# Leaky ReLU as one ScalarE function, attention vectors folded in eight stages, W0 loaded whole, four pairs in a new order

## The chip, the cores and the metric

The kernel runs on the 8 NeuronCores of one Trainium2 chip. Each core has a matrix engine (TensorE, PE), a vector engine (VectorE, DVE), an activation engine (ScalarE, ACT), a general one (GpSimd, POOL) and a sync engine (SyncE, SP) that issues DMAs. The engines run their own instruction lists in order and meet at semaphores. Every core works on its own eighth of the batch with the same program. The metric is the device time of the slowest core, in microseconds.

## What is computed

`x` is 64 graphs of 128 nodes with 256 features, in float32; `adj` is one 128 by 128 adjacency for all. Four layers follow, each as `x = layernorm(x + layer(x))`:

```python
# L0: graph attention, one head, slope 0.2
Wh = x @ W;  e = (Wh @ a_src)[:, None] + (Wh @ a_dst)[None, :]
e = where(e >= 0, e, 0.2 * e);  out = softmax(mask(e)) @ Wh
# L1: masked attention, 8 heads of 32, projections Wq Wk Wv Wo with biases
# L2: graph attention with 4 heads (slope 0.01, elu), then one output head over
#     the 1024 joined features (slope 0.01, elu), then relu(out@w1+b1)@w2+b2 + out, layernorm
# L3: deg * (x @ Wi + b) + adj @ (x @ Wj)
```

The two scores of a graph-attention layer, `Wh @ a`, are computed as `x @ (W @ a)`: the products `W @ a` ("folding" the attention vectors) are done once on VectorE and stand as extra columns behind the weight.

## The kernel before

A core has 8 graphs and treats them as four **pairs** (G = 2), numbered 0 to 3. A stage of a pair is written `name.pair`: `wh_0.2` is the first graph's product with W0 in pair 2. The tables in `ORDER` give for each engine the sequence of all stages of all pairs; nothing else schedules the work. A pair owns two PSUM banks. The stages are, in order of a pair's life: `wh_0`, `wh_1` (x @ W0), `wc` (only pair 0: the score columns afterwards), `g0a` (mask and scores into PSUM on TensorE), `g0b` (leaky ReLU and row minimum), `g0c` (softmax exponentials), `pt0`, `av0` (attention times values), `n0`, `n0b` (layernorm), `x1T` (transposes), `q`, `k`, `v`, then twice four heads: `s0`, `s1` (scores), `e0` to `e3` (exponentials on ScalarE, reciprocal on VectorE, scaling on GpSimd), `p0` to `p3` (transposes), `o`, `wo`, `n1`, `x2T`, `er`, `g2a` to `g2d`, `gx`, `hT0` to `hT3` (the four-head layer), `wh3`, `g3a` to `g3c`, `pt3`, `av3`, `o3T`, `f1`, `f2`, `n2`, `n3`, `x3T`, `mj`, `mi`, `am`, `n4`, and the store.

Scores are kept negated, so the leaky ReLU is a minimum of z and slope·z. ScalarE writes slope·z into `m` (`g0b`, `g2b`, `g3b`, all through the helper in line 337), VectorE takes the minimum with z from PSUM (line 584 for `g2b`, line 592 for `g0b` and `g3b`), and then reduces it to the row minimum (lines 586 and 595).

Folding: `W0_` (line 512 through `product`) makes 4 products of W0; `Wout_` makes 16 of `WOUT` in one piece and a scaled third column (line 579); `Wa_` makes 16 of `WH` in one piece. `att_h` and `att_out` lie in memory that pairs 3 and 2 use later, so `x1T.2` and `x1T.3` wait on ScalarE for `Wouta_ok` and `Wa_ok`.

Loads: SyncE issues, in this order, `xt.0`, `adj`, `adj_t`, `xt.1`, `xn.0`, `wqkvo` (1 MB), `xn.1`, `rowsb` (0.64 MB), `xt.2`, `xn.2`, `xt.3`, `xn.3`, `wout`, `att_out`, `wh_w`, `att_h`, `wffn`. ScalarE issues W0 (256 rows of 1 KB in memory, since the tile has three more columns), `att0` and `colsb`. `wh_0` and `wh_1` of a pair wait for its `xt`. A float32 matmul stands in the trace as two records, so a product of 256 columns with two row chunks is four.

Of the kernel before, what the change touches and what calls it, by code (L numbers as in the profile page):

```python
# [15 lines left out]
P = 128  # L16
D = 256
C = D // P
G = 2
# [24 lines left out]
        p2.3 p3.3 x2T.2 gx0.1 o.3 gx1.1 wo.3 hT0.1 hT1.1 er.2 x2T.3 hT2.1 hT3.1 g2a0.2 g3a.0 er.3 g2a1.2 wh3_0.1 wh3_1.1
        g2d0.2 g2d1.2 g2a0.3 gx0.2 pt3.0 gx1.2 g3a.1 av3.0 hT0.2 hT1.2 o3T.0 g2a1.3 hT2.2 hT3.2 pt3.1 f1.0 av3.1 wh3_0.2
        wh3_1.2 g2d0.3 g2d1.3 f2.0 gx0.3 gx1.3 g3a.2 o3T.1 hT0.3 hT1.3 pt3.2 f1.1 hT2.3 hT3.3 f2.1 av3.2 wh3_0.3 wh3_1.3 o3T.2
        g3a.3 f1.2 x3T.0 f2.2 pt3.3 av3.3 mj.0 mi.0 o3T.3 am.0 f1.3 x3T.1 x3T.2 f2.3 mj.1 mi.1 am.1 mj.2 mi.2 x3T.3 am.2 mj.3
# [7 lines left out]
        hT2.1 hT3.1 g2b0.2 er.3 g2b1.2 g2c0.2 g2c1.2 g3b.0 g3c.0 gx0.2 pt3.0 gx1.2 av3.0 hT0.2 g3b.1 hT1.2 g3c.1 g2b0.3 pt3.1
        hT2.2 hT3.2 g2b1.3 av3.1 g2c0.3 g2c1.3 f2.0 gx0.3 gx1.3 g3b.2 hT0.3 g3c.2 pt3.2 hT1.3 n2.0 n2b.0 hT2.3 hT3.3 f2.1 n2.1
        av3.2 n3.0 n2b.1 n3.1 n3b.0 n3b.1 g3b.3 g3c.3 pt3.3 f2.2 n2.2 av3.3 n2b.2 n3.2 n3b.2 mi.0 am.0 f2.3 n2.3 n4.0 n2b.3
        n3.3 mi.1 n4b.0 n3b.3 am.1 n4.1 mi.2 am.2 n4.2 n4b.1 mi.3 am.3 n4.3 n4b.2 n4b.3""",
    "ACT": """
        wh_0.0 wh_1.0 wc.0 g0b.0 wh_0.1 wh_1.1 g0c.0 g0b.1 g0c.1 wh_0.2 wh_1.2 wh_0.3 wh_1.3 g0b.2 x1T.0 g0b.3 q.0 g0c.2 g0c.3  # L60
        v.0 x1T.1 q.1 e0.0 v.1 e1.0 e0.1 e1.1 e2.0 e3.0 x1T.2 e2.1 e3.1 q.2 o.0 x1T.3 v.2 q.3 x2T.0 e0.2 er.0 e1.2 g2b0.0
        g2b1.0 o.1 g2c0.0 g2c1.0 v.3 g2d0.0 g2d1.0 e2.2 gx0.0 e3.2 gx1.0 e0.3 e1.3 x2T.1 er.1 hT0.0 hT1.0 g2b0.1 o.2 g2b1.1
        g2c0.1 hT2.0 hT3.0 g2c1.1 g2d0.1 e2.3 e3.3 g2d1.1 wh3_0.0 wh3_1.0 gx0.1 x2T.2 o.3 gx1.1 hT0.1 hT1.1 x2T.3 er.2 hT2.1
        hT3.1 g2b0.2 er.3 g2b1.2 g2c0.2 g3b.0 g2c1.2 g3c.0 wh3_0.1 wh3_1.1 g2d0.2 g2d1.2 gx0.2 gx1.2 av3.0 hT0.2 g3b.1 hT1.2
        g2b0.3 g3c.1 g2b1.3 o3T.0 hT2.2 hT3.2 av3.1 g2c0.3 g2c1.3 f1.0 g2d0.3 wh3_0.2 wh3_1.2 g2d1.3 gx0.3 gx1.3 g3b.2 o3T.1
        g3c.2 hT0.3 hT1.3 f1.1 hT2.3 hT3.3 av3.2 wh3_0.3 wh3_1.3 o3T.2 g3b.3 f1.2 x3T.0 g3c.3 av3.3 mj.0 o3T.3 f1.3 x3T.1 mj.1
        x3T.2 mj.2 x3T.3 mj.3""",
    "POOL": """
# [1022 lines left out]
```

## Time and profile before

| | |
|---|---|
| median of 3 runs | 229.72 us (228.56 to 229.73) |
| the profiled execution | 228.66 us |
| its slowest core's span | 226.9 us (core 7; the others 222.9 to 226.8) |
| PE, DVE, ACT, POOL busy | 207.1, 142.8, 113.4, 59.4 us |
| read from memory by a core | 8.92 MB |

The span is from a core's first to its last instruction; the execution's own time is 1.8 us longer. Busy time says how full an engine is; the waits view says what an engine stood idle for; the timeline gives single stretches. The granted clock (PEclk) is a share of TensorE's full 2.4 GHz, and 0.50 is 1.2 GHz.

### The profile page before, as it was taken

The page shows a single profiled execution, that of the slowest core. Times are in us where ns is not written, and L with a number is a line of the kernel's source. Part 1 is how long each engine was busy: PE and PEld are TensorE (multiplying, and loading weights), DVE is VectorE, ACT ScalarE, POOL GpSimd, SP SyncE. Part 2 cuts the span into 40 slices and gives each one's busy share as a digit, 9 for nine tenths or more (in the row PEclk, how much of TensorE's full clock was granted, in tenths as well). Part 3 has the DMA queues.
Part 4 walks back from the last instruction along what each step waited for, and adds up shares of the span by engine and source line. Part 5 has one row for each costly group of instructions (what it writes and reads, how often), then busy time and mean ns, then how long its engine had stood idle before and what let it go on. Part 6 is the DMA issues. An engine that isn't in the chain of part 4 may idle for free.

```text
span 226.9 us, 3421 instructions; the slowest of 8 cores (222.9 to 226.9 us)
## 1 busy us (share of the span) xinstructions
PE 207.1 (91%) x1192; PEld 166.9 (74%) x1192; DVE 142.8 (63%) x413; ACT 113.4 (50%) x374; POOL 59.4 (26%) x91
## 2 busy tenths in 40 slices
PE   0798999778989999999999999999999999999980
PEld 0476878556868867888868886888858887788860
DVE  0446899699985884387226551477035794676974
ACT  2126462756436968698245575497537524332110
POOL 8000430355135336414401031001200141211331
PEclk9999999889999999999999999999999999999997
DMA  5899950000000000000000000000000000000112
GB/s 115 267 331 313 326 222 3 0 3 0 0 3 3 0 4 0 0 3 0 0 0 3 0 0 0 3 1 1 0 0 3 0 0 0 0 3 0 46 46 94
DMA packets 5521, 10.18 MB, mean 45 GB/s; under 512 B 512, under 2 KB 4096, under 8 KB 4992
## 3 DMA queue, kind: packets, MB, share of 16 engines
q1 hardware_dynamic: 4944, 9.44, 12.6%
q10 hardware_dynamic: 560, 0.53, 1.2%
q8 instruction: 9, 0.15, 0.2%
q14 instruction: 8, 0.07, 0.1%
HBM read 8.92 MB, written 1.05 MB: 44 GB/s over the span
## 4 chain that ended last, share of the span: by engine, by line
PE 76%; DVE 16%; DMA 3%; ACT 2%; issue 1%; POOLq 0%; ACTq 0%; DVEq 0%; POOL 0%
PE ps L804 17%; PE ps L791 15%; PE ps L978 12%; PE ps L955 6%; DVE scrap L512 6%; DMA att<-in_att_rows 3%; PE ps L886 3%; PE ps L896 3%; PE ps L786 2%; PE ps L945 2%; PE ps L995 2%; PE ps L849 2%; PE ps L1037 2%; PE ps L925 2%; PE ps L937 1%
## 5 line engine op out<-in xcount | busy, mean ns | idle before, releaser
L804 PE MATMUL ps<-hT,wh_w 128*128 128x256 f32 x128 | 29.5, 381 | 0.0
L978 PE MATMUL ps<-wout,hT 128*128 128x259 f32 x128 | 28.8, 382 | 0.0
L978 PEld LDWEIGHTS ps<-wout,hT 128*128 128x128 f32 x128 | 24.1, 190 | 3.7
L312 POOL TENSOR_TENSOR n_ve<-n_mv,eps_t 128x2 f32<-128x2 f32 x20 | 4.4, 221 | 83.6 <-DVE n_mv L604 83.6
L804 PEld LDWEIGHTS ps<-hT,wh_w 128*128 128x128 f32 x128 | 23.8, 190 | 3.3 <-issue 0.2
L342 ACT ACTIVATE m<-m,top 128x128 f32<-128x128 f32 x48 | 18.6, 392 | 4.3 <-DVE top L595 3.9
L321 POOL TENSOR_TENSOR m<-m,top 128x512 f32<-128x512 f32 x8 | 8.3, 1039 | 43.1 <-DVE top L692 43.1
L791 PE MATMUL ps<-w,xt 128*128 128x259 f32 (+2 forms) x40 | 12.3, 457 | 7.3 <-DMA w<-in_weights 6.8
L704 DVE SCALAR_TENSOR_TENSOR hT<-he,ps 128x512 f32<-128x512 f32 x16 | 11.0, 685 | 9.1 <-ACT he L337 8.8
L791 PEld LDWEIGHTS ps<-w,xt 128*128 128x128 f32 x40 | 9.4, 265 | 9.4 <-DMA w<-in_weights 6.7
L804 PE MATMUL ps<-x1T,wqkvo 128*128 128x256 f32 x64 | 15.1, 384 | 0.6 <-ACT x1T L337 0.6
L337 ACT ACTIVATE wh<-ps 128x259 f32<-128x259 f32 (+2 forms) x17 | 6.1, 373 | 19.0 <-PE ps L791 12.7
L955 PE MATMUL ps<-p,x2n 128*128 128x512 f32 x32 | 15.4, 609 | 0.0
L314 POOL TENSOR_TENSOR n_rs<-n_ve,pow_t 128x2 f32<-128x2 f32 x20 | 14.9, 746 | 1.6
L791 PE MATMUL ps<-wffn,cT 128*128 128x256 f32 x64 | 15.2, 380 | 0.0
L397 ACT ACTIVATE sm_a<-ps,s1min 128x128 f32<-128x128 f32 x32 | 11.3, 371 | 6.5 <-DVE s1min L654 6.4
L666 DVE COPY pT<-ps 128x512 f32<-128x512 f32 x16 | 10.4, 680 | 5.4 <-PE ps L896 5.4
L804 PEld LDWEIGHTS ps<-x1T,wqkvo 128*128 128x128 f32 x64 | 11.7, 190 | 2.7 <-ACT x1T L337 1.0
L337 ACT ACTIVATE he<-ps 128x512 f32<-128x512 f32 x16 | 9.5, 592 | 8.3 <-PE ps L804 8.3
L301 POOL TENSOR_TENSOR sm_a<-sm_a,s1rec 128x512 f32<-128x512 f32 x8 | 8.3, 1043 | 19.7 <-DVE s1rec L660 19.7
L698 DVE COPY hT<-ps 128x512 f32<-128x512 f32 x8 | 5.5, 692 | 12.6 <-PE ps L955 12.6
L791 PEld LDWEIGHTS ps<-wffn,cT 128*128 128x128 f32 x64 | 12.1, 190 | 1.9 <-ACT cT L337 0.2
(151 smaller groups left out, 452.1 us busy)
## 6 DMA issues: line engine op xcount, KB each, us to landing
xt<-in_x_t SPq DMA_DIRECT2D x4, 256.0 KB, 10.2
xn<-in_x_n SPq DMA_DIRECT2D x4, 256.0 KB, 11.7
wqkvo<-in_weights SPq DMA_DIRECT2D x1, 1024.0 KB, 12.5
wout<-in_weights SPq DMA_DIRECT2D x1, 1024.0 KB, 11.2
wh_w<-in_weights SPq DMA_DIRECT2D x1, 1024.0 KB, 12.5
att_h<-in_att_rows SPq DMA_DIRECT2D x1, 1024.0 KB, 14.4
wffn<-in_weights SPq DMA_DIRECT2D x1, 1024.0 KB, 16.4
out_x<-xo SPq DMA_DIRECT2D x4, 256.0 KB, 2.2
```

The lines of the kernel that those rows point to most:

```text
L301: nc.gpsimd.tensor_tensor(g.sm[u % 2][:], g.sm[u % 2][:], g.s1rec[:, u % 2].unsqueeze(2).to_broadcast([P, R, P]), ALU.mult).then_inc(S["s_ ...
L314: nc.gpsimd.tensor_tensor(g.rs[:, k], g.ve[:, k], pow_t[:], ALU.pow).then_inc(S[f"n{k}_rs"], 1)
L337: return nc.scalar.activation(dst, src, func, **kw)
L342: made = nc.scalar.activation(m[:, k], m[:, k], ACT.Exp, bias=small(0)[:, k:k + 1], scale=-1.0, accum_out=small(1)[:, k:k + 1])
L397: made = nc.scalar.activation(g.sm[w][:, j], g.bank(w, slice(j * P, (j + 1) * P)), ACT.Exp, bias=g.s1min[:, w, j:j + 1], scale=-1.0, accum ...
L512: V.tensor_tensor_reduce(out=scrap[:, chain[0] % 2], in0=weight_, in1=vector, scale=scale, scalar=0.0, op0=ALU.mult, op1=ALU.add, accum_ou ...
L666: V.tensor_copy(g.pT[u][:].rearrange("p j n -> p (j n)"), g.bank(u % 2)).then_inc(S["p1"], 1)
L704: V.scalar_tensor_tensor(g.hT[:, h].rearrange("p c n -> p (c n)"), g.he[:, h % 2], -1.0, g.bank(h % 2), ALU.add, ALU.max).then_inc(S["h_f" ...
L791: made = T_.matmul(g.bank(bank, slice(off, off + width)), xT[:, c, node(b)], w[:, c, 0:width], start=begin and c == 0, stop=end and c == C ...
L804: made = T_.matmul(g.bank(bank, slice(t * G * P, (t + 1) * G * P)), w[:, c, t * P:(t + 1) * P], xT[:, c], start=c == 0, stop=c == C - 1)
L955: T_.matmul(g.bank(c), g.x2n[:, b, c * P:(c + 1) * P], g.p2[:, b], start=True, stop=True).then_inc(S["g_ps"], 1)
L978: made = T_.matmul(g.bank(b, slice(0, D + 3)), g.hT[:, k // C, k % C, node(b)], WOUT[:, k], start=k == 0, stop=k == H2 * C - 1)
```

## The change

It has six parts. (1) ScalarE computes the leaky ReLU at once, as a parametric ReLU with scale = slope and alpha = 1/slope, so VectorE's minimum goes away and only the row reduction stays. (2) W0 is loaded into a tile of its own (`W0_in`, 128 rows of 2 KB), used from there by pair 0; ScalarE copies it beside the score columns (`W0.0`) for the other pairs; the third score column goes, so widths are 258 for 259. (3) `att0` is issued by SyncE right after `xt.0`; `adj` and `adj_t` by ScalarE after W0. (4) TensorE multiplies zeros (4 products of 256 columns) as soon as GpSimd has cleared `WA`. (5) The 16 products of `WOUT` and of `WH` are cut into four stages each, `att_h` and `att_out` get memory of their own, and the two waits in `x1T` go. (6) All `ORDER` tables are rewritten.

```diff
-        W0 = sb("w0", [P, C, D + 3])
+        W0, W0_in = sb("w0", [P, C, D + 2]), sb("w0_in", [P, C, D])
+        att_h, att_out = sb("att_h", [P, 2 * H2, D]), sb("att_out", [P, 2, D])
...
             load_t(turns[0])
-            sp.dma_start(adj_i, adj).then_inc(S["adj_in"], 16)
-            sp.dma_start(adjt_i, adj_t).then_inc(S["adj_in"], 16)
+            sp.dma_start(att0[:].rearrange("p k d -> p (k d)"), att_rows[:, 0:2 * D]).then_inc(S["att0_in"], 16)
...
+            nc.gpsimd.memset(WA[:], 0.0).then_inc(S["Wa_z"], 1)
             nc.gpsimd.memset(ident[:], 0.0).then_inc(S["ident"], 1)
...
-            act.dma_start(W0[:, :, 0:D], weight("W0", C * D).rearrange("p (c d) -> p c d", c=C)).then_inc(S["W0_in"], 16)
-            act.dma_start(att0[:].rearrange("p k d -> p (k d)"), att_rows[:, 0:2 * D]).then_inc(S["att0_in"], 16)
+            act.dma_start(W0_in[:].rearrange("p c d -> p (c d)"), weight("W0", C * D)).then_inc(S["W0_in"], 16)
+            act.dma_start(adj_i, adj).then_inc(S["adj_in"], 16)
+            act.dma_start(adjt_i, adj_t).then_inc(S["adj_in"], 16)
...
+            def leaky(dst, src, slope, **kw):
+                return copy(dst, src, ACT.Prelu, scale=slope, alpha=1.0 / slope, **kw)
+            def W0_(g):
+                act.wait_ge(S["W0_in"], 16)
+                copy(W0[:, :, 0:D], W0_in[:]).then_inc(S["W0_all"], 1)
...
             def x1T(g):
-                if g.i == 2:
-                    act.wait_ge(S["Wouta_ok"], 1)
-                elif g.i == 3:
-                    act.wait_ge(S["Wa_ok"], 1)
...
-                    copy(g.m2[:, b].rearrange("p h n -> p (h n)"), g.bank(b), scale=SLOPE2).then_inc(S["g2_m"], 1)
+                    leaky(g.m2[:, b].rearrange("p h n -> p (h n)"), g.bank(b), SLOPE2).then_inc(S["g2_m"], 1)
...
-            def least(g, n, z, m, small, count):
+            def least(n, m, small, count):
                 dve.wait_ge(S[n + "_m"], count)
-                V.tensor_tensor(m, m, z, ALU.min).then_inc(S[n + "_l"], 1)
-                dve.wait_ge(S[n + "_l"], count)
                 V.tensor_reduce(small(0), m, AX, ALU.min).then_inc(S[n + "_top"], 1)
...
+            def Wout_(h):
+                def fn(g):
+                    if h == 0:
+                        dve.wait_ge(S["Wout_in"], 32)
+                    for c in range(C):
+                        for k in range(2):
+                            product(WOUT[:, h * C + c, 0:D], att_out[:, k], WOUT[:, h * C + c, D + 1 - k:D + 2 - k], -1.0 if k else -SLOPE2)
...
+            pe.wait_ge(S["Wa_z"], 1)
+            for _ in range(WARM):
+                T_.matmul(ps[:, 2 * NG - 1, 0:D], WA[:, 0], WA[:].rearrange("p c n -> p (c n)"), start=True, stop=True)
```

Of the order two places matter below. The first is VectorE from the end of pair 0's first layernorm to its first scores. Before (`kk` is `k`, `s1min` the row minimum of `s`, the 16 ISA rows of `wout` the fold):

```order
L611 TENSOR_SCALAR xn_1<-xn_1,n_mv,n_rs 128x256 x2
L647 TENSOR_SCALAR kk_0<-ps,colsb 128x256 x2
L512 ISA scrap,wout<-wout,att_out_2 128x256
L512 ISA wout 128x1
L512 ISA scrap,wout<-wout,att_out_2 128x256
L512 ISA wout 128x1
...
L579 TENSOR_SCALAR wout<-wout 128x8
L654 TENSOR_REDUCE s1min<-ps 128x4 x2
L647 TENSOR_SCALAR kk_1<-ps,colsb 128x256 x2
```

After, on the same engine and stretch, with the first four products ahead of `kk_0`:

```order
L517 ISA scrap,wout<-wout,att_out 128x256
L517 ISA wout 128x1
L629 COPY p0_2<-ps 128x256
L649 TENSOR_SCALAR kk_0<-ps,colsb 128x256 x2
...
L636 SCALAR_TENSOR_TENSOR xn_2<-ps,top0,xn_2 128x256 x2
L636 SCALAR_TENSOR_TENSOR xn_3<-ps,top0,xn_3 128x256 x2
...
L656 TENSOR_REDUCE s1min<-ps 128x4 x2
L613 TENSOR_SCALAR xn_2<-xn_2,n_mv,n_rs 128x256 x2
L613 TENSOR_SCALAR xn_3<-xn_3,n_mv,n_rs 128x256 x2
L649 TENSOR_SCALAR kk_1<-ps,colsb 128x256 x2
```

Four products stay ahead of the first `s1min`, twelve go behind `kk_1`, and pairs 2 and 3 finish their first layernorm (`xn_2`, `xn_3`) in this stretch.

The second place is TensorE from the first scores (`kk_0,qq_0`, stage `s0.0`) to the second half of pair 0's heads (`s1.0`). Before:

```order
L886 MATMUL ps<-kk_0,qq_0 128x128 x8
L804 MATMUL ps<-x1T_1,wqkvo 128x256 x8
L791 MATMUL ps<-wqkvo,x1T_1 128x256 x4
L843 MATMUL ps<-ident,m0_3 128x128 x2
L881 MATMUL ps<-mask_r,ident_b 128x512 x2
L886 MATMUL ps<-kk_1,qq_1 128x128 x8
L849 MATMUL ps<-wh_2,p0_2 128x256 x2
L896 MATMUL ps<-ident,sm_a_0 128x128 x4
L896 MATMUL ps<-ident,sm_b_0 128x128 x4
L881 MATMUL ps<-mask_r,ident_b 128x512 x2
L886 MATMUL ps<-kk_0,qq_0 128x128 x8
```

After:

```order
L890 MATMUL ps<-kk_0,qq_0 128x128 x8
L807 MATMUL ps<-x1T_1,wqkvo 128x256 x8
...
L794 MATMUL ps<-wqkvo,x1T_1 128x256 x4
L807 MATMUL ps<-x1T_2,wqkvo 128x256 x4
L885 MATMUL ps<-mask_r,ident_b 128x512 x2
L890 MATMUL ps<-kk_1,qq_1 128x128 x8
L807 MATMUL ps<-x1T_3,wqkvo 128x256 x4
L900 MATMUL ps<-ident,sm_a_0 128x128 x4
L807 MATMUL ps<-x1T_2,wqkvo 128x256 x4
L900 MATMUL ps<-ident,sm_b_0 128x128 x4
L794 MATMUL ps<-wqkvo,x1T_2 128x256 x4
```

The projections of pairs 2 and 3 (`x1T_2`, `x1T_3`) now stand between the scores and the transposes of pair 0, where before little stood between them.

## Rows read from the trace of the kernel before

**Rows 1.** The page of core 7: span, and busy time of each engine.

```profile
span 226.9 us, 3421 instructions; the slowest of 8 cores (222.9 to 226.9 us)
PE 207.1 (91%) x1192; PEld 166.9 (74%) x1192; DVE 142.8 (63%) x413; ACT 113.4 (50%) x374; POOL 59.4 (26%) x91
```

**Rows 2.** Stretches, core 7: us; PE, PEld, DVE, ACT, POOL busy; PEclk, DMA, GB/s.

```profile
80.00:120.00 40.00, 40.00 (x278) 30.58 (x277) 21.59 (x48) 25.17 (x91) 14.21 (x16) 1.00 0.01 1
...
24.00:64.00 40.00, 36.69 (x253) 29.04 (x251) 37.27 (x137) 20.71 (x90) 12.67 (x15) 0.96 0.19 67
...
43.40:46.80 3.40, 2.68 (x11) 1.99 (x9) 2.23 (x5) 2.91 (x16) 0.69 (x1) 0.50 0.00 0
```

**Rows 3.** Timeline, core 7, TensorE: start us, us, line, operation, records [idle before].

```profile
6.75 3.78 PE L791 MATMUL ps<-w,xt 128*128 128x256 f32 x8 [6.75 <-DMA w<-in_weights]
11.10 1.84 PE L791 MATMUL ps<-w,xt 128*128 128x3 f32 x8 [0.56 <-ACT wh L337]
...
20.25 2.79 PE L791 MATMUL ps<-w,xt 128*128 128x259 f32 x12
...
32.96 1.16 PE L886 MATMUL ps<-kk,qq 32*128 32x128 f32 x16
...
219.52 1.03 PE L1037 MATMUL ps<-mj,adj_t 128*128 128x256 f32 x4
```

**Rows 4.** TensorE's waits on core 7: us in total, times, longest us.

```profile
PE ps L791 <- DMA w<-in_weights: 6.8, 1, 6.8
PE ps L881 <- DVE pT L666: 1.6, 2, 0.8
PE ps L881 <- ACT val L337: 1.5, 1, 1.5
PE ps L804 <- ACT x1T L337: 0.6, 1, 0.6
```

**Rows 5.** Timeline, core 3, TensorE, the first 18 us.

```profile
4.93 3.77 PE L791 MATMUL ps<-w,xt 128*128 128x256 f32 x8 [4.93 <-DMA w<-in_weights]
9.27 1.03 PE L791 MATMUL ps<-w,xt 128*128 128x3 f32 x8 [0.56 <-ACT wh L337]
...
17.52 2.87 PE L791 MATMUL ps<-w,xt 128*128 128x259 f32 x12 [1.11 <-DMA xt<-in_x_t]
```

**Rows 6.** Tile xt, core 7: the issues of xt.2 and xt.3, and their landings.

```profile
L230 SPq DMA_DIRECT2D xt<-in_x_t x1: 1092/1092/1092, 7.5 to 7.5; - x1
DMA to landing us min/median/max: 11.6/11.6/11.6
...
L230 SPq DMA_DIRECT2D xt<-in_x_t x1: 769/769/769, 9.4 to 9.4; - x1
DMA to landing us min/median/max: 12.0/12.0/12.0
```

**Rows 7.** Timeline, core 7, VectorE: the first product of W0.

```profile
8.64 0.43 DVE L512 CUSTOM_DVE_ANT_0 scrap<-w,att 128x256 f32<-128x256 f32 x1 [8.64 <-DMA att<-in_att_rows]
```

**Rows 8.** The view of the cores: two of the eight.

```profile
core 3: 223.2 us, clock 0.993
...
core 7: 226.9 us, clock 0.987
```

**Rows 9.** Timeline, core 7, VectorE: the first product of WOUT, and the first `s1min`.

```profile
32.19 0.93 DVE L512 CUSTOM_DVE_ANT_0 scrap<-wout,att_out 128x256 f32<-128x256 f32 x1
...
38.43 1.28 DVE L654 TENSOR_REDUCE s1min<-ps 128x4 f32<-128x512 f32 x2
```

**Rows 10.** VectorE and ScalarE by line, core 7: busy us, mean ns | idle before.

```profile
L584 DVE TENSOR_TENSOR m<-m,ps 128x512 f32<-128x512 f32 x8 | 5.4, 679 | 0.7 <-ACT m L337 0.7
L592 DVE SCALAR_TENSOR_TENSOR m<-ps,wh,m 128x128 f32<-128x128 f32 x16 | 4.8, 341 | 3.5 <-ACT m L337 3.5
...
L337 ACT ACTIVATE m<-ps 128x512 f32<-128x512 f32 x8 | 4.7, 590 | 0.9 <-PE ps L937 0.9
...
L337 ACT ACT_TABLE_LOAD x1 | 1.3, 1283 | 2.3 <-issue 2.3
```

More of the change, by code:

```diff
@@ L44 @@
[L44 to L47, printed above, removed]
+        wh_0.0 wh_1.0 wc.0 g0a.0 wh_0.1 wh_1.1 pt0.0 g0a.1 av0.0 wh_0.2 wh_1.2 wh_0.3 pt0.1 wh_1.3 g0a.2 x1T.0 av0.1 g0a.3 q.0
@@ L55 @@
[L55 to L58, printed above, removed]
-    "ACT": """
[L60 to L67, printed above, removed]
@@ L362, in g0b @@
                 for b in range(G):
[L363 removed]
+                    made = leaky(g.m0[:, b], g.bank(0, node(b)), SLOPE0, bias=g.wh[:, b, D + 1:D + 2])
                 made.then_inc(S["g0_m"], 1)
@@ L452, in fn @@
                     act.wait_ge(S["wh3_ps"], g.pe(f"wh3_{b}"))
-                    copy(g.wh3[:, b], g.bank(b, slice(0, D + 3))).then_inc(S["wh3"], 1)
+                    copy(g.wh3[:, b], g.bank(b, slice(0, D + 2))).then_inc(S["wh3"], 1)
                 return fn
@@ L458, in g3b @@
                 for b in range(G):
-                    made = copy(g.m3[:, b], g.bank(0, node(b)), scale=SLOPE2, bias=g.wh3[:, b, D + 2:D + 3])
+                    made = leaky(g.m3[:, b], g.bank(0, node(b)), SLOPE2, bias=g.wh3[:, b, D + 1:D + 2])
                 made.then_inc(S["g3_m"], 1)
@@ L491, in _ @@
             rounds("ACT", {
-                "wh_0": wh_(0), "wh_1": wh_(1), "wc": wc, "g0b": g0b, "g0c": g0c, "x1T": x1T, "q": q, "v": v,
+                "W0": W0_, "wh_0": wh_(0), "wh_1": wh_(1), "wc": wc, "g0b": g0b, "g0c": g0c, "x1T": x1T, "q": q, "v": v,
                 "e0": probs(0), "e1": probs(1), "e2": probs(2), "e3": probs(3), "o": heads, "x2T": x2T, "er": er,
@@ L573, in Wout_ @@
-            def Wout_(g):
-                dve.wait_ge(S["Wout_in"], 32)
-                for k in range(2):
-                    for c in range(H2 * C):
-                        product(WOUT[:, c, 0:D], att_out[:, k], WOUT[:, c, D + k:D + k + 1], -1.0)
-                dve.wait_ge(S["chain"], chain[0])
-                V.tensor_scalar(WOUT[:, :, D + 2], WOUT[:, :, D], SLOPE2, None, ALU.mult).then_inc(S["Wouta_ok"], 1)
-            def least(g, n, z, m, small, count):
+                    if h < H2 - 1:
+                        return
@@ new lines, in fn @@
+                    dve.wait_ge(S["chain"], chain[0])
+                    dve.wait_ge(S["Wa_z"], 1)
+                    for k in range(2):
+                        for again in range(2):
+                            a = 64 * again + 32 * k
+                            made = V.tensor_copy(WA[:, :, a:a + H2], raw_Wa[:, :, k * H2:(k + 1) * H2])
+                    link(made)
+                    dve.sem_inc(S["Wa_ok"], 1)
+                return fn
+            def Wout_(h):
+                def fn(g):
+                    if h == 0:
+                        dve.wait_ge(S["Wout_in"], 32)
+                    for c in range(C):
+                        for k in range(2):
+                            product(WOUT[:, h * C + c, 0:D], att_out[:, k], WOUT[:, h * C + c, D + 1 - k:D + 2 - k], -1.0 if k else -SLOPE2)
+                    if h == H2 - 1:
+                        dve.wait_ge(S["chain"], chain[0])
+                        dve.sem_inc(S["Wouta_ok"], 1)
+                return fn
@@ L707, in g3b @@
             def g3b(g):
-                least_one(g, "g3", g.bank(0, slice(0, G * P)).rearrange("p (g n) -> p g n", g=G), g.m3, g.wh3[:, :, D:D + 1], lambda j: g.top3[:, j])
+                least("g3", g.m3[:], lambda j: g.top3[:, j], g.all)
             def g3c(g):
@@ L769, in _ @@
             rounds("DVE", {
-                "masks": masks, "W0": W0_, "Wh": Wa_, "Wout": Wout_, "rows": rows_,
+                "masks": masks, "W0": W0_, **{f"Wh{h}": Wa_(h) for h in range(H2)},
+                **{f"Wout{h}": Wout_(h) for h in range(H2)}, "rows": rows_,
                 "g0b": g0b, "g0c": g0c, "pt0": pt0, "av0": av0, "n0": n0, "k": k, "s0": scores(0), "s1": scores(1),
```

104 lines of the change are left out of this document (51 added, 53 removed).

## The prediction

> **What bounds the kernel now.** I read the page first: TensorE is busy 207.1 of 226.9 us, the next engine 142.8 [rows 1]. So the span is TensorE's work, plus the time in which it stands idle, plus what a lower clock adds. The stretch from 80 to 120 us is full, 40.00 of 40.00 [rows 2]. After the last product, which ends at 220.55, there is a tail of 6.3 us that the change leaves alone [rows 3]. Of the 19.8 us of idle time that tail is one part, and 6.8 us until W0 has landed are another [rows 4]. Then, between 24 and 64 us, TensorE is busy 36.69 of 40 and VectorE 37.27: VectorE is nearly the bound there [rows 2]. The waits that end in that stretch are 1.6 for `pT`, 1.5 for `val` and 0.6 for `x1T`, together 3.7 us [rows 4]. The remaining 3.0 us are short waits.
>
> Two places have a low clock. From 43.40 to 46.80 the granted clock is 0.50, 1.2 of 2.4 GHz, soon after TensorE had stood idle for 1.5 us [rows 2, 4]; 2.68 us of products ran at half speed, which costs 2.68 / 2 = 1.3 us. At the start no granted clock below 1 is recorded, but the products show it: the first 8 records take 3.78 us, 0.47 each, 12 later ones of the same kind 2.79, 0.23 each [rows 3]. On core 3 the small products of `wc` take 1.03 us where core 7 needs 1.84 [rows 3, 5]: core 3's clock had risen by then, core 7's had not.
>
> **What the start is worth.** Core 3 is a natural experiment for a start that goes well. W0 landed at 4.93, its clock rose early, and it was ready for `wh_0.2` at 17.52 - 1.11 = 16.41, but had to wait those 1.11 us for `xt.2` [rows 5]. On core 7 `xt.2` lands at 7.5 + 11.6 = 19.1 and `xt.3` at 9.4 + 12.0 = 21.4 [rows 6]. It begins `wh_0.2` at about 20.4 (the group starts at 20.25, overlapping the one before it), and at 0.22 us a record it comes to `wh_0.3`, eight records later, at 22.2 [rows 3]. So whatever the change does ahead of pair 2's and 3's input can bring core 7 no more than 22.2 - 21.4 = 0.8 us, and core 3 next to nothing. That holds for W0 in one piece, for `att0` earlier (VectorE waited for it until 8.64 [rows 7]), for the zero products and for the missing minimum in `g0b`. The bytes ahead of `xt.2` stay the same and SyncE issues one DMA fewer, so I leave the landings where they are. **Term 1: -0.8 us.** Bounds: 0, if `att0` in SyncE's queue pushes them back by as much, and -1.3, if `xt.3` comes half a microsecond earlier.
>
> **What the start may cost.** The faster TensorE gets through the first stages, the longer it stands before `xt.2`. With core 3's pace, 16.41 - 4.93 = 11.5 us from W0, core 7 would be ready at 18.2. The change shortens that pace: the two minima of line 592 (2 x 0.34 = 0.7 [rows 10]) leave the chain, `att0` comes earlier, and 8 records at 0.23 instead of 0.47 save up to 1.9 where `att0` doesn't hide them. Ready between 15 and 18 against 19.1 is 1 to 4 us idle. After 1.5 us of idling core 7's clock fell to 0.50 for 3.4 us [rows 2, 4]; core 3, whose start had a gap of 1.11, kept 0.993 as the mean of its span where core 7 has 0.987 [rows 5, 8]. So on the slowest core a fall is likelier than not, and it costs up to 3.4 / 2 = 1.7 us, since `wh`, `x1T`, `q` and `k` follow densely. **Term 2: +1.2 us**, between 0 and 1.7 and nearer the upper end, as the idle time is longer than the one that brought a fall. The Trainium skill, "TensorE: Matmul & The Clock Gate", section "Why this matters for your kernels", advises products in advance to warm the clock and warns that an idle gap between bursts of matmuls brings it back to half. By that rule the zero products earn something only if no gap follows them, and here two do, one until W0 and one until `xt.2`. The fall at 43.40 agrees with it.
>
> **The middle, 24 to 64 us.** Before, VectorE runs all 16 products of `WOUT` in one piece from 32.19 on, and the first `s1min` comes only at 38.43, though its scores were complete at 32.96 + 1.16 = 34.1 [rows 3, 9]. The exponentials follow `s1min`, `val` is copied among them, and TensorE waits 1.5 us for that and then twice 0.8 for `pT`, because little independent work stands between (the second place of the order above). The change puts 4 products (0.93 + 3 x 0.35 = 2.0 us) ahead of `kk_0` and 12 behind `kk_1`, and gives TensorE `q`, `k` and `v` of pairs 2 and 3 to do meanwhile, 8 records or 1.7 us each. I followed both new lists by hand from `xt.3` on, with the durations of the rows: `s0.0` ends near 36, its `s1min` near 38.6; the 12 products end near 45, `p0.0` is possible near 46.4 and TensorE comes to it at 47. It finds work all the way. But VectorE has hardly a free microsecond in it: 37.27 of 40 before, 8 x 0.34 = 2.7 us less through the minima of `g0b` [rows 2, 10], and some 5 us of `k`, `s0` and `p0` of pairs 2 and 3 moved ahead of the last fold. So I take three quarters of the 3.7 us. **Term 3: -2.8 us**; bounds 0 (VectorE is the bound all through) and -3.7. The wait of `x1T` is the sure part of it, since `att_h` now has its own memory. Without a gap of 1.5 us the clock doesn't fall at 43.4: **term 4: -1.3 us**, bounds 0 and -1.3.
>
> **What I take at nothing.** ScalarE's leaky ReLU stands for the scaled copy one for one. No row shows a parametric ReLU; I take the copy's 590 ns for 128x512, and twice that would be 4.7 us more on an engine busy 113.4 of 226.9, hidden where TensorE is full [rows 1, 10]. Both kernels have one table load, 1.28 us [rows 10], so no switch of tables comes in. VectorE loses 8 x 0.68 = 5.4 us in `g2b` and 4.8 in `g0b` and `g3b` [rows 10]; what lies beyond 64 us is beside a full TensorE and brings nothing on the end. The copy of W0 (0.6 us by the same row) runs while ScalarE would wait for `wc`. One column less, in 152 records of 259, is under 0.1 us. The zero products need 8 x 0.47 = 3.8 us from about 1.2 on, so they are done when W0 lands, 4.93 at the earliest [rows 5]; a few tenths more would be hidden by `xt.2`. The new order beyond 64 us: at its densest place, `g2` of pairs 2 and 3 together, 16 exponentials, at most 0.59 us each or 9.4, stand beside three halves of `wh3`, 48 records or 10.5 us. Between `f2.3` and `x3T.3`, the last long chain, stands one transposition more than before. I expect no new wait over 0.3 us; as bounds I keep -1.0 (short waits go) and +2.
>
> **The sum**, on core 7: -0.8 + 1.2 - 2.8 - 1.3 = -3.7, so a span of 223.2. With the 1.8 us around the span the execution takes 225.0, against its own 228.66. That was a good execution: the median of the runs is 229.72. Falls of the clock differ from run to run, so I place the median of the new kernel 0.6 us, about half of that distance, above the sum: **225.6 us**, 1.8% under 229.72. Core 3 by the same terms is at 223.2 + 1.2 - 2.8 = 221.6; the slow cores still decide.
>
> **Rivals.** First, *better*: the clock stays up and VectorE keeps up: -0.8 - 3.7 - 1.3 = -5.8, which gives 222.9 to 223.5. For it speaks that core 3 stood 1.11 us before `xt.2` and lost nothing; against it, VectorE's load. Second, *the middle stays VectorE's*: of term 3 only 1.2 us come, and the fall of the clock merely moves to the start (+1.7): -0.8 + 1.7 - 1.2 - 1.3 = -1.6, 227.1 to 227.7; with 2 us of new waits beyond 64 us besides, 229.1 to 229.7, no change. Third, *slower*: the clock falls before `xt.2` and stays down as long as on core 7 at the start, some 9 us from 6.75 on, where gaps of about 0.5 us lay between the products [rows 3]; that costs 4.6. Its place is `wh_0.2` to `k.0`, and it decides if TensorE meets further gaps there, waiting for `xt.3` and for VectorE's `rows.0`. The middle is then VectorE's altogether (term 3 at 0): -0.8 + 4.6 - 1.3 = +2.5, 231.2 to 231.8. Against it: from `wh_0.3` on I find no wait in the new lists. Fourth, *the zero products don't raise the clock*: the first 8 real records still take 0.47 us each. That changes the sum only in term 2, which shrinks, as TensorE reaches `xt.2` later: 224.4 to 225.6, inside the forecast.
>
> **Chances.** The forecast with its neighbours, 223.8 to 227.0: 0.50. Better: 0.18. The second rival as a small gain: 0.10; as no change: 0.11. Slower: 0.11. A measurement here tells 0.5%, 1.15 us, from no change. Faster by more than that: 0.78; within it: 0.11; slower: 0.11. The range may leave out 2 in 10: from 222.0 (all at the good end, the short waits gone too) to 230.0 (no change).
>
> **What would show it.** In the new profile: a wait of 1 to 4 us for `xt`; `wh_0.2` starting when `xt.2` lands, near 19 on slow cores and 17.4 on fast ones; PEclk 0.50 somewhere from 17 to 23 and not near 43; the waits for `val` and `x1T` gone and those for `pT` under 1 us; `m` on ScalarE at 0.59 us; VectorE busy near 132 us. The prediction is wrong if `xt.2` lands much earlier (more gain), if TensorE's waits for VectorE in 30 to 64 us stay above 2 us, or if 80 to 200 us shows an idle TensorE.

## The result, and the profile after

The changed kernel takes **223.56 us** in the median of its four executions (222.66, 222.8, 224.31 and 257.4) where the kernel before takes 229.39. In the last of the four, as in some executions of other kernels, the clock was lower on one die; ratios and traces here leave such executions out, and the median of the other three is 222.8. The ratio is 0.9738, 95% interval [0.9676, 0.9799]. The forecast was 225.6, range 222.0 to 230.0. The profiled execution took 222.8 us, and its slowest core is now core 3 with a span of 221.1.

The page of core 3, against [rows 1]:

```profile
span 221.1 us, 3412 instructions; the slowest of 8 cores (216.7 to 221.1 us)
...
PE 206.8 (94%) x1200; PEld 167.9 (76%) x1200; DVE 134.6 (61%) x387; ACT 113.4 (51%) x375; POOL 58.7 (27%) x91
```

TensorE is as busy as before in a span 5.8 us shorter. But 3.8 us of that busy time are the zero products, which do no work and lie where it used to stand idle for W0. Its waits on core 3 (us in total, times, longest us), against [rows 4]:

```profile
PE ps L794 <- DMA xt<-in_x_t: 2.5, 1, 2.5
PE ps L794 <- DMA w_in<-in_weights: 1.7, 1, 1.7
PE ps L1047 <- POOL wa L262: 1.2, 1, 1.2
PE ps L885 <- DVE pT L668: 0.6, 1, 0.6
```

`val` and `x1T` are gone, of `pT` one wait of 0.6 is left, and a new one of 2.5 for `xt.2` stands first. Stretches of core 3, columns as in [rows 2]:

```profile
80.00:120.00 40.00, 39.83 (x256) 31.33 (x255) 20.53 (x47) 28.60 (x87) 12.29 (x14) 1.00 0.00 1
24.00:64.00 40.00, 40.00 (x265) 32.84 (x263) 38.18 (x126) 23.60 (x99) 15.65 (x17) 1.00 0.21 72
20.41:23.82 3.41, 3.41 (x9) 2.63 (x8) 0.00 (x0) 0.39 (x1) 0.00 (x0) 0.50 1.00 313
```

From 24 to 64 us TensorE is busy 40.00 of 40 (36.69 before), although VectorE is fuller than before, 38.18 of 40 for 37.27. The half clock is now at 20.41 instead of 43.40. The timeline of TensorE on core 3, against [rows 3]:

```profile
1.17 3.78 PE L1047 MATMUL ps<-wa 128*128 128x256 f32 x8 [1.17 <-POOL wa L262]
6.67 3.70 PE L794 MATMUL ps<-w_in,xt 128*128 128x256 f32 x8 [1.73 <-DMA w_in<-in_weights]
10.94 1.02 PE L794 MATMUL ps<-w,xt 128*128 128x2 f32 x8 [0.57 <-ACT wh L339]
...
19.68 4.54 PE L794 MATMUL ps<-w,xt 128*128 128x258 f32 x12 [2.49 <-DMA xt<-in_x_t]
...
36.08 1.16 PE L890 MATMUL ps<-kk,qq 32*128 32x128 f32 x16
...
213.71 1.03 PE L1041 MATMUL ps<-mj,adj_t 128*128 128x256 f32 x4
```

The zero products run at half rate and so do the 8 records after them (3.70 us). `wh_0.2` begins at 19.68, when `xt.2` has landed, and its 12 records take 4.54 instead of 2.79, since the clock falls in them. A core whose loads land early, core 2, against [rows 5]:

```profile
4.93 2.58 PE L794 MATMUL ps<-w_in,xt 128*128 128x256 f32 x8
8.57 1.05 PE L794 MATMUL ps<-w,xt 128*128 128x2 f32 x8 [1.07 <-DVEq L528]
...
17.05 2.86 PE L794 MATMUL ps<-w,xt 128*128 128x258 f32 x12 [0.84 <-DMA xt<-in_x_t]
```

Here the zero products did raise the clock (2.58 us for the 8 records), and the time won was waited away for the score columns and `xt.2`. Core 6 waited longest of all for `xt.2`, and its clock stayed up, 2.85 us for the 12 records:

```profile
20.39 2.85 PE L794 MATMUL ps<-w,xt 128*128 128x258 f32 x12 [3.09 <-DMA xt<-in_x_t]
```

The issues of `xt.2` and `xt.3` on core 3 and their landings, against [rows 6]:

```profile
L232 SPq DMA_DIRECT2D xt<-in_x_t x1: 2458/2458/2458, 6.4 to 6.4; - x1
...
DMA to landing us min/median/max: 13.1/13.1/13.1
```

```profile
L232 SPq DMA_DIRECT2D xt<-in_x_t x1: 1468/1468/1468, 9.8 to 9.8; - x1
...
DMA to landing us min/median/max: 12.3/12.3/12.3
```

They land at 19.5 and 22.1 (19.1 and 21.4 on core 7 before). VectorE on core 3, against [rows 7, 9]:

```profile
8.27 0.43 DVE L517 CUSTOM_DVE_ANT_0 scrap<-w_in,att 128x256 f32<-128x256 f32 x1 [8.27 <-DMA att<-in_att_rows]
...
30.85 0.42 DVE L517 CUSTOM_DVE_ANT_0 scrap<-wout,att_out 128x256 f32<-128x256 f32 x1
...
38.09 1.26 DVE L656 TENSOR_REDUCE s1min<-ps 128x4 f32<-128x512 f32 x2
...
41.73 0.41 DVE L517 CUSTOM_DVE_ANT_0 scrap<-wout,att_out 128x256 f32<-128x256 f32 x1
```

The first `s1min` is hardly earlier than before (38.09, 38.43), but TensorE comes to the scores only at 36.08 and has work to do until the probabilities are there. The view of the cores, against [rows 8], and ScalarE's and VectorE's lines on core 3, against [rows 10]:

```profile
core 3: 221.1 us, clock 0.986
...
core 7: 217.1 us, clock 0.992
```

```profile
L339 ACT ACTIVATE m<-ps 128x512 f32<-128x512 f32 x8 | 4.5, 595 | 1.0 <-PE ps L941 1.0
...
L339 ACT ACT_TABLE_LOAD x1 | 1.3, 1283 | 2.7 <-issue 2.7
```

The parametric ReLU takes 595 ns where the scaled copy took 590, with one table load.

**Start and rest apart.** The third graph product with the inputs of pairs 2 and 3 (`wh_0.3`) cuts every core's time in two. The point is the end of the row with 12 records in the timelines above. Before it lies what loads and the first stages decide; behind it, to the end of the last product, lies all else; the tail after that is 6.3 us everywhere. The stretches from that point to the last product, the kernel before on cores 7 and 3 (columns as in [rows 2]):

```profile
23.04:220.55 197.51, 192.72 (x1141) 155.54 (x1138) 130.50 (x364) 106.72 (x354) 52.84 (x69) 0.99 0.05 19
```

```profile
20.39:216.82 196.43, 191.46 (x1140) 154.63 (x1138) 130.44 (x364) 106.71 (x354) 52.34 (x68) 1.00 0.06 21
```

and the changed kernel on core 3:

```profile
24.22:214.74 190.52, 189.19 (x1140) 154.95 (x1138) 123.40 (x343) 106.72 (x355) 51.65 (x68) 1.00 0.05 18
```

The rest takes 196.4 us on five cores of the kernel before and 197.5 or 197.7 on the three whose clock falls near 43 (0, 4, 7), and 190.5 or 190.6 on all eight cores after. So the rest gained 5.9 us, and 7.0 where the fall went too. The start gained nothing: that point lies at 21.7 us in the mean of the eight cores before (20.1 to 23.0) and at 21.9 after (19.9 to 24.2). On the slowest cores: +1.2 at the start, -7.0 in the rest, -5.8 in all.

### The profile page after: what moved, and what is told of

Same layout as the page of the kernel before. It is cut to its first block, busy times and chain, and to the rows that moved or that the text cites. A ratio compares the mean times of both kernels' runs of the same rounds, so it can differ in the third digit from the quotient of the medians.

```text
span 221.1 us, 3412 instructions; the slowest of 8 cores (216.7 to 221.1 us)
## 1 busy us (share of the span) xinstructions
PE 206.8 (94%) x1200; PEld 167.9 (76%) x1200; DVE 134.6 (61%) x387; ACT 113.4 (51%) x375; POOL 58.7 (27%) x91
## 4 chain that ended last, share of the span: by engine, by line
PE 80%; DVE 8%; DMA 6%; SPq 2%; issue 1%; POOL 1%; POOLq 0%; ACT 0%; DVEq 0%
PE ps L807 21%; PE ps L794 17%; PE ps L982 13%; PE ps L959 6%; DMA xt<-in_x_t 6%; PE ps L789 3%; PE ps L890 2%; DVE scrap L517 2%; DVE pT L668 2%; PE ps L929 2%; DVE s1min L656 2%; PE ps L949 2%; PE ps L1041 2%; PE ps L999 2%; PE ps L941 1%; PE ps L900 1%
## 5 line engine op out<-in xcount | busy, mean ns | idle before, releaser
L982 PE MATMUL ps<-wout,hT 128*128 128x258 f32 x128 | 28.8, 380 | 0.0
L339 ACT ACTIVATE wh<-ps 128x258 f32<-128x258 f32 (+2 forms) x17 | 6.2, 372 | 27.7 <-PE ps L982 14.6
L597 DVE TENSOR_REDUCE top<-m 128x2 f32<-128x256 f32 (+1 forms) x16 | 8.5, 544 | 13.4 <-ACT m L339 13.4
L315 POOL TENSOR_TENSOR n_rs<-n_ve,pow_t 128x2 f32<-128x2 f32 x20 | 14.3, 713 | 1.6
L959 PE MATMUL ps<-p,x2n 128*128 128x512 f32 x32 | 14.6, 594 | 0.0
L402 ACT ACTIVATE sm_b<-ps,s1min 128x128 f32<-128x128 f32 x32 | 11.6, 408 | 0.0
L794 PE MATMUL ps<-w,xt 128*128 128x258 f32 (+1 forms) x32 | 8.5, 414 | 3.1 <-DMA xt<-in_x_t 2.5
## 6 DMA issues: line engine op xcount, KB each, us to landing
wout<-in_weights SPq DMA_DIRECT2D x1, 1024.0 KB, 10.1
wffn<-in_weights SPq DMA_DIRECT2D x1, 1024.0 KB, 16.6
```

The lines of the kernel that those rows point to most:

```text
L315: nc.gpsimd.tensor_tensor(g.rs[:, k], g.ve[:, k], pow_t[:], ALU.pow).then_inc(S[f"n{k}_rs"], 1)
L339: return nc.scalar.activation(dst, src, func, **kw)
L402: made = nc.scalar.activation(g.sm[w][:, j], g.bank(w, slice(j * P, (j + 1) * P)), ACT.Exp, bias=g.s1min[:, w, j:j + 1], scale=-1.0, accum ...
L597: V.tensor_reduce(small(0), m, AX, ALU.min).then_inc(S[n + "_top"], 1)
L794: made = T_.matmul(g.bank(bank, slice(off, off + width)), xT[:, c, node(b)], w[:, c, 0:width], start=begin and c == 0, stop=end and c == C ...
L959: T_.matmul(g.bank(c), g.x2n[:, b, c * P:(c + 1) * P], g.p2[:, b], start=True, stop=True).then_inc(S["g_ps"], 1)
```

## The experiments

Most edits are read by the same two numbers: the length of the rest, and the point where it begins.

**The changed kernel again**, unchanged, as the measure for those on the same chip.

> The changed kernel once more, beside the other runs of this series, as their measure. Expected: 0.974 of the kernel before, some 223.4 us; TensorE's idle time after the third product of W0 with pair 2's and 3's input 1.5 us, against 4.8 before.

223.28 us, ratio 0.9771 [0.9715, 0.9827]. The rest is 190.5 on all eight cores, its beginning 21.9 in the mean.

**Without the products of zeros.**

```diff
-        UNITS, WARM = 15, 4
+        UNITS, WARM = 15, 0
```

> The changed kernel without the four zero products. Theory A (the landing of xt.2 bounds the start): the time stays within 0.5 us of the changed kernel, wh_0.2 still starts when xt.2 lands (near 17 and 19.7 us), the wait for xt is up to 1.5 us shorter on cores whose clock the zero products had raised. Theory B (a warm TensorE shortens the start): 1 to 2 us slower than the changed kernel.

222.77 us, 0.9713 [0.9681, 0.9745], as theory A has it; the rest 190.5, its beginning 22.1 in the mean. The zero products bring 0.2 us on an average core at the start and nothing on the end.

**VectorE's minimum put back** into the changed kernel, with the third score column it needs.

```diff
-                    made = leaky(g.m0[:, b], g.bank(0, node(b)), SLOPE0, bias=g.wh[:, b, D + 1:D + 2])
+                    made = copy(g.m0[:, b], g.bank(0, node(b)), scale=SLOPE0, bias=g.wh[:, b, D + 1:D + 2])
...
+                V.tensor_tensor(m, m, z, ALU.min).then_inc(S[n + "_l"], 1)
+                dve.wait_ge(S[n + "_l"], count)
                 V.tensor_reduce(small(0), m, AX, ALU.min).then_inc(S[n + "_top"], 1)
```

> The changed kernel with the scaled copy on ScalarE and the minimum on VectorE again (and the third score column), all orders kept. Theory A (the order frees the middle, the ReLU gives VectorE 2.7 us of room there): VectorE busy again near 145 us, 1 to 2.5 us slower than the changed kernel, all of it before 80 us. Theory B (the ReLU on ScalarE is the main source): 4 us slower or more. Theory C (VectorE is not the bound even in the middle): under 0.5 us.

227.24 us, 0.9915 [0.9882, 0.9947], 4.0 us more than the changed kernel in the same job. Core 1, from the point to the last product:

```profile
22.00:216.33 194.33, 190.68 (x1141) 154.74 (x1138) 132.26 (x364) 107.32 (x355) 51.49 (x68) 1.00 0.06 20
```

VectorE works 8.9 us more, the rest is 3.8 longer. TensorE's waits on that core, those that the changed kernel doesn't have on its core 1:

```profile
PE ps L858 <- ACT m L348: 1.5, 2, 1.0
...
PE ps L993 <- DVE hT L717: 0.8, 1, 0.8
...
PE ps L921 <- DVE pT L679: 0.5, 1, 0.5
```

Of the first, 1.0 lies ahead of the point. Counted from the point, this core comes to the first `q` (8 records `wqkvo,x1T`) at 8.45 us (30.45 - 22.00) where core 1 of the changed kernel comes to it at 7.24. It loses nothing more until the wait for `pT` at 87 us (0.5), then 1.0 by the one for `hT` near 128 and 1.0 behind that. So the size is about that of theory B, and theory A's "all of it before 80 us" is wrong: 1.2 of the 3.8 us lie before it.

**The leaky ReLU alone**, in the kernel before: the same function on ScalarE, the minimum gone, all else as it was.

```diff
-                    copy(g.m2[:, b].rearrange("p h n -> p (h n)"), g.bank(b), scale=SLOPE2).then_inc(S["g2_m"], 1)
+                    leaky(g.m2[:, b].rearrange("p h n -> p (h n)"), g.bank(b), SLOPE2).then_inc(S["g2_m"], 1)
...
-                V.tensor_tensor(m, m, z, ALU.min).then_inc(S[n + "_l"], 1)
-                dve.wait_ge(S[n + "_l"], count)
```

> The kernel before with the leaky ReLU on ScalarE alone. Theory A: the minima of g0b.2 and g0b.3 (1.2 us) stand ahead of the 16 products of WOUT, so the first s1min comes 1.2 us earlier and the wait for val shrinks by about that, and with a shorter gap the clock may stay up near 43 us: 1 to 2.5 us faster than before; nothing beyond 64 us. Theory B (the ReLU is the main source of the change): 4 us faster or more. VectorE busy near 133 us in both.

227.62 us, 0.9938 [0.991, 0.9965]: 1.4 us by the ratio, of it 0.8 in the rest (195.7 for 196.4), since the wait for `val` is 0.75 us where it was 1.5, and no fall of the clock near 43. The same part is worth 0.8 in the old order and 3.8 in the new one.

**That, and memory of their own** for `att_h` and `att_out`, without the waits in `x1T`.

```diff
+        att_h, att_out = sb("att_h", [P, 2 * H2, D]), sb("att_out", [P, 2, D])
...
-                if g.i == 2:
-                    act.wait_ge(S["Wouta_ok"], 1)
-                elif g.i == 3:
-                    act.wait_ge(S["Wa_ok"], 1)
```

> The kernel before with the leaky ReLU on ScalarE and, in addition, memory of their own for att_h and att_out and without the two waits of x1T; the order and the folds in one piece stay. Theory A (the rest of the gain, some 4.4 us beyond the 1.4 of the leaky ReLU alone, is the new order together with the folds in stages): 226.5 to 227.6, and of TensorE's waits only the 0.6 for x1T is gone. Rival B (the shared memory held back pairs 2 and 3 and with them everything after): 224.5 or less.

227.64 us, 0.9931 [0.9897, 0.9964]. Core 5:

```profile
23.98:219.55 195.57, 191.31 (x1140) 154.72 (x1138) 121.75 (x344) 106.77 (x354) 52.31 (x68) 1.00 0.06 19
```

The memory brings 0.1 us: the wait for `x1T` (0.6) went and one of 0.65 for `kk` came in its place. The new order has `x1T.2` and `x1T.3` ahead of most of the folds, so it needs the memory, but the memory earns nothing by itself. What is left, 195.6 to 190.5, is 5.1 us for the new order of all engines with its folds in stages. The next two runs try these one without the other.

**Folds in stages in the old order** (with own memory, the minimum still on VectorE). The order of VectorE:

```diff
-n0b.1 k.0 Wout.0 s0.0
-k.1 ... s0.1 p0.0 p1.0 ... s1.0 p0.1 ... s1.1 p2.0 p3.0 n0b.3 e2.1 Wh.0 e3.1
+n0b.1 k.0 Wout0.0 s0.0
+k.1 ... s0.1 Wout1.0 p0.0 p1.0 ... s1.0 Wout2.0 p0.1 ... s1.1 Wout3.0 Wh0.0 p2.0 p3.0 n0b.3 Wh1.0 e2.1 e3.1 Wh2.0 Wh3.0
```

> The kernel before with att_h and att_out in their own memory, without the two waits in x1T, and with the folds cut in stages on VectorE; the other engines' orders are those of before. Theory A: 12 products (4.1 us) leave the way of the first s1min, so the wait for val (1.5) and for x1T (0.6) go and with them the fall of the clock near 43 us (1.3 on cores that had it); the products come back between the scores of pairs 0 and 1, where little independent work stands, so the waits for pT grow by 1 to 2 us: 1 to 2.5 us faster than before. Theory B (the folds alone are the whole change): 5 us faster or more. Theory C (without the new order of TensorE they only move the wait): under 0.7 us.

234.33 us, 1.0209 [1.0134, 1.0284]: slower than before, against every theory. Core 3, TensorE's waits, and its stretch of low clock:

```profile
PE ps L886 <- DVE pT L670: 4.0, 2, 2.1
```

```profile
51.31:58.13 6.82, 6.82 (x34) 6.15 (x35) 6.75 (x29) 3.39 (x17) 2.44 (x4) 0.50 0.00 0
```

Each piece of 1.4 us stands ahead of copies of `pT` for which TensorE has nothing else to do. The wait for `pT` is 4.0 us, 1.6 in the kernel before [rows 4], and then the clock falls for 6.8 us, up to 3.4 us more; on this core the rest is 200.2 for 196.4. Placed there, pieces cost more than the whole.

**The new order, folds in one piece**: all 16 products of `WOUT` where four stood (ahead of `kk_0`), all of `WH` after `e3.1`.

```diff
-g0c.2 Wout0.0 pt0.2 k.0 ... k.1 Wout1.0 Wout2.0 Wout3.0 e0.0 ... Wh0.0 ... Wh1.0 ... Wh2.0 ... e3.1 Wh3.0
+g0c.2 Wout0.0 Wout1.0 Wout2.0 Wout3.0 pt0.2 k.0 ... k.1 e0.0 ... e3.1 Wh0.0 Wh1.0 Wh2.0 Wh3.0
```

> The changed kernel with the 16 products of WOUT in one piece ahead of kk_0, and the 16 of WH in one piece behind e3.1. Theory A (the cut folds matter): 12 products more, 4.1 us, stand ahead of kk_0 and of the first s1min, TensorE waits about 4 us before s0.0, 2.5 to 4 us slower than the changed kernel. Theory B (the new order of TensorE has enough independent work to hide a whole fold): under 1 us slower.

235.25 us, 1.0262 [1.0221, 1.0303]: 12 us slower than the changed kernel in the same series, where I had expected 2.5 to 4. Core 3, TensorE's waits, and its two stretches of low clock:

```profile
PE ps L885 <- DVE pT L668: 4.7, 1, 4.7
PE ps L853 <- DVE p L629: 4.0, 2, 3.7
```

```profile
36.66:40.07 3.41, 3.41 (x12) 2.05 (x11) 2.74 (x9) 0.60 (x1) 0.00 (x0) 0.50 0.00 0
77.62:84.45 6.83, 6.22 (x57) 4.68 (x58) 4.96 (x13) 1.25 (x5) 2.89 (x4) 0.50 0.00 0
```

The fold of `WOUT` holds the copy of `p0_2` back to 34.5 (a wait of 3.7), the fold of `WH` holds `pT` back to 77.5 (4.7). Behind each the clock falls, and half of 3.41 + 6.22 busy us, the most that it can cost, is 4.8: together up to 13.2, and the rest is 202.5 where it was 190.5. I had priced the waits and not the clock.

So either one alone, placed as here, makes the kernel slower. That is not yet a proof that the cutting itself matters. In the changed kernel 12 of the 16 products of `WOUT` also run in one piece (4.1 us from 41.73 on, behind `k.1`); what this run changed is that they stand ahead of `p0_2` and `k.0`. A whole fold at that later place was not tried, nor pieces at other places in the old order. What the runs show is that the same 4.1 us of VectorE cost nothing behind `k.1` and up to 12 us, with the fold of `WH`, ahead of what TensorE waits for.

**The loads of pairs 2 and 3 earlier**, in the changed kernel.

```diff
             load_t(turns[1])
             load_n(turns[0])
+            load_t(turns[2])
+            load_t(turns[3])
+            load_n(turns[1])
             sp.dma_start(wqkvo[:].rearrange("p k c d -> p (k c d)"), weight("Wq", 4 * C * D)).then_inc(S["Wqkvo_in"], 16)
-            load_n(turns[1])
             sp.dma_start(rowsb[:], rows).then_inc(S["rows_in"], 16)
-            load_t(turns[2])
             load_n(turns[2])
-            load_t(turns[3])
             load_n(turns[3])
```

> The changed kernel with xt.2 and xt.3 issued right behind xn.0, ahead of xn.1, wqkvo and rowsb. Theory A (at the start the landing of xt.2 and xt.3 is the bound): xt.2 lands near 12 to 14 us, the wait for xt (0.8 to 2.7 us) and the clock's fall behind it (1.7) go, wh_0.2 starts near 16 to 17 on slow cores; 2 to 4 us faster than the changed kernel if VectorE can follow. Theory B (VectorE, full from 20 to 60 us, is the next bound): only 0 to 1 us faster, and new waits for VectorE in the middle.

Ratio 0.9636 [0.9574, 0.9698], from two executions (221.07 and 220.86). `xt.2` lands at 10.0 to 12.9 instead of 16.7 to 20.3 and the wait for it is gone on all cores; the rest begins at 19.4 in the mean instead of 21.9. Cores that come to it earliest (at 17.3 to 18.1) pay some of it back, 190.7 to 192.8 for the rest, waiting for VectorE's `p`. The same kernel once more:

> The changed kernel with xt.2 and xt.3 loaded ahead of xn.0 and wqkvo (products of zeros kept), once more and in more rounds, since only two undisturbed runs of it stand (221.07 and 220.86). Theory A (the gain over the changed kernel is real, 2 to 3 us): median 220.5 to 221.7, ratio to the kernel before 0.962 to 0.968. Rival B (those two runs were lucky in their landings): 222.3 or more, ratio above 0.97.

**220.84 us**, 0.962 [0.9594, 0.9647], the fastest version here. Its slowest core (core 5), TensorE at that point, with no wait ahead of it and no fall in it:

```profile
18.42 2.78 PE L794 MATMUL ps<-w,xt 128*128 128x258 f32 x12
```

**The same loads in the kernel before** (same diff).

> The kernel before with the same early issue of xt.2 and xt.3. Theory A: only its early cores waited for xt (0.6 to 1.5 us), the slowest came to it after the landing, and in the middle VectorE is the bound: within 0.7 us of the kernel before. Theory B: the landings bound it as well: 2 us faster.

Two executions took 228.59 and 228.39, against a median of 229.34 of the kernel before in that series; no interval can be given. Its slowest core begins the rest at 22.96 and needs 197.5, fall included. On that evidence, which is thin, the load order became a limit through the change.

**Early loads without the zero products.**

```diff
-        UNITS, WARM = 15, 4
+        UNITS, WARM = 15, 0
```

> The changed kernel with xt.2 and xt.3 loaded ahead of xn.0 and wqkvo, and without the products of zeros. Theory A (the zero products earn nothing, whatever follows): equal to the version that has both, 220.5 to 221.5, ratio to the kernel before 0.96 to 0.967. Rival B (with no gap before xt.2 left, a clock that is up early is kept, and the zero products are worth 0.5 to 1.5 us): 221.5 to 223, granted clock below 1 up to 16 us on more cores than with them.

221.33 us, 0.9671 [0.9627, 0.9715]. The rest begins at 20.3 in the mean, 0.9 later than with the zeros (19.4 in both runs), but the slowest cores differ less (22.8 against 22.5 and 21.2), and the two intervals overlap. The clock is up later without them: by 10.1 us on three cores, where with them it was up by then on six and on all eight. So with no gap behind them the zeros seem to earn something on most cores, though W0 landed at other times in each run; whether the slowest core gains too, up to half a microsecond, is not settled.

**Four zero products just ahead of `wh_0.2`**, where TensorE waits for `xt.2`.

```diff
+                    if g.i == 2 and b == 0:
+                        for _ in range(4):
+                            T_.matmul(ps[:, 2 * NG - 1, 0:D], WA[:, 0], WA[:].rearrange("p c n -> p (c n)"), start=True, stop=True)
                     pe.wait_ge(S[f"xt_in{g.i}"], 16)
```

> The changed kernel with four more products of zeros directly ahead of wh_0.2, in the time in which TensorE waits for xt.2. Theory A (the fall of the clock behind that wait is what the start pays, 1.2 to 1.7 us on a core that has it; the fill of 0.9 to 1.9 us lies inside a wait of 0.8 to 2.7): no granted clock of 0.50 behind 12 us on most cores, 0.5 to 1.5 us faster than the changed kernel, 221.8 to 223. Rival B (landings decide, and on fast-landing cores the fill itself delays wh_0.2 by up to 1 us): within 0.5 us of the changed kernel.

222.31 us, 0.9718 [0.967, 0.9765], which can't be told from the changed kernel. Behind the wait for `xt.2` the clock falls on one core (1), on two (3 and 4) in the changed kernel. But the rest begins at 22.5 in the mean, no earlier than the 21.9 without the fill, as B has it. Cores 3 and 1:

```profile
20.69 2.88 PE L794 MATMUL ps<-w,xt 128*128 128x258 f32 x12 [1.40 <-DMA xt<-in_x_t]
```

```profile
20.65 4.57 PE L794 MATMUL ps<-w,xt 128*128 128x258 f32 x12 [1.91 <-DMA xt<-in_x_t]
```

On core 3 the clock stays up (2.88 us where the changed kernel's core 3 needed 4.54), on core 1 it fell all the same. A fall avoided and a fill paid come to nothing on the end; loading `xt` earlier removes the gap instead of filling it, and is worth more.

## Why the prediction was right, and where it was not

The sign and the range held, and so did the places where time was to be won and lost. But one step of the reasoning was wrong (term 3), another brought nothing (term 1), and these two errors pull against each other: the rest gained more than forecast, the start lost more. That the time lies in the range is in part luck: it is 2.0 us under the forecast, outside the band of 223.8 to 227.0 that had a chance of 0.50, and 1.6 above the lower end.

- **Term 1, the start, -0.8: it did not come.** The bound was well placed: `xt.2` and `xt.3` landed as before (19.5 and 22.1), and all that the first stages won was waited away. The loads left where they were, nothing could be won, and `xt.3` came 0.7 later on the slowest core than on core 7 before; landings differ by that much from core to core, and I had no term for it. The run with early loads confirms the cause: the rest begins 2.5 us earlier on average.
- **Term 2, the clock at the start, +1.2: right in kind, right on core 3** (4.54 for 2.79 us of products, +1.7). Together with term 1 the forecast was +0.4 for the start and the slowest core shows 24.22 - 23.04 = +1.2. The reason that I gave, a wait longer than the 1.5 us that had brought a fall, doesn't carry: five cores waited over 2 us for `xt.2` (2.67, 2.49, 2.35, 3.09 and 2.13 on cores 0, 3, 4, 6 and 7), and only on 3 and 4 did the clock fall behind it. Four other cores (0, 1, 2 and 6) fall earlier, at 9.6 to 12.4, in the first stages. That the slowest core is one of the two was luck for the term.
- **Term 3, the middle, -2.8: the failed step.** The waits named were the right ones, and they came about where I had followed them: `s0.0` ended at 37.2 (forecast 36), `s1min` began at 38.09 (38.6), the 12 products were done by 46 (45), `p0.0` began at 48.50 (47). But I took off a quarter because VectorE had "hardly a free microsecond". It has hardly one, 38.18 of 40, and in this stretch TensorE waits for none of it, since it has the projections of pairs 2 and 3 meanwhile. A full VectorE is a limit only when TensorE runs out of other work. The rest fell by 5.9 us without any clock term, beyond the bound of -3.7: idle time from 5.0 to 1.3 (196.43 - 191.46, 190.52 - 189.19), which is 3.6, and TensorE's busy time by 2.3, from 191.46 to 189.19 with the same 1140 records. The second is what I had no term for. Part of it comes with the waits: a record of 128 columns lasts 0.27 us, but in a stream the next one starts 0.11 us after it (4 records in 0.60 us), so each wait leaves about 0.16 us of the last record uncovered, which counts as busy. With seven waits of 0.15 us or more in the rest before and four after (core 3) that is an estimated 0.5 us. The 32 records `p,x2n` are another 0.8 (15.4 us before, 14.6 after). Why those are shorter, and the other microsecond, stays open.
- **Term 4, the fall at 43.4, -1.3: right**, measured 197.5 - 196.4 = -1.1, and no core falls there any more.
- **At nothing.** The parametric ReLU (595 for 590 ns) and its one table load were right. "At nothing" was wrong for the minimum's removal beyond 64 us: I said what lies beside a full TensorE brings nothing, but with the minimum back the rest is 3.8 us longer, and 2.6 of them lie beyond 80 us, with a wait as late as `hT` at 128 us. In the new order TensorE stays full only with these 8.9 us of VectorE gone, while in the old one they were worth 0.8. VectorE was busy 134.6, 2.6 above the forecast; see the last section.
- **Rivals.** In time *better* came (222.9 to 223.5, -5.8 on the slowest core), though not as described: VectorE kept up, the clock at the start did not. I gave it 0.18 because of VectorE's load, which was the same wrong step. *Slower* stayed away: from `wh_0.3` to 63 us TensorE met no gap on any core. *The zero products don't raise the clock* was true of two cores (3 and 5). I had concluded that zero products earn something only if no gap follows them, and the runs agree: without them 0.2 us are lost on average where the gap before `xt.2` stands, and 0.9 where it is gone.
- **What a gap does.** The Trainium skill, "TensorE: Matmul & The Clock Gate", section "Why this matters for your kernels", warns that an idle gap between bursts of matmuls brings the clock back to half. The gaps that it warns of are longer than the 1.5 us ahead of the fall at 43.40, so that the two agree, as the prediction has it, is true of the kind only. In these traces the length of a gap alone does not decide: 3.09 us passed without a fall on core 6, and on core 0 the clock fell behind 1.68, 1.31 and 0.31 us.

## What to carry to other kernels

Where an engine off the path is full, ask whether the engine on the path has other work while it waits; if so, the full engine costs nothing, and if not, a piece of 1.4 us in the wrong place costs more than itself. Price a wait together with the clock that may fall behind it: a wait of 1.5 us was followed by a fall on three of eight cores here, and 8.4 us of waits took 12. And when a start is bounded by a landing, move the load: 2.5 us on average came from three moved lines of issue order, after everything done to the first stages had brought none.
